# Adding the experts' results in the order of their loads, and storing the output by two tiles from within the last stage

**Profile.** How to read it: one execution, slowest core, us unless ns; L and a number is a source line. 1 busy time by engine, 2 the same in 40 slices (tenths; PEclk the granted TensorE clock), 3 DMA queues, 4 the chain that set the end, 5 groups by cost and what they waited for, 6 DMA issues and landing times. The chain is left out here.

```text
span 4464.1 us, 78710 instructions
## 1 busy us (share of the span) xinstructions
PE 3717.4 (83%) x30590; PEld 2361.6 (53%) x30590; DVE 2981.2 (67%) x5212; ACT 1912.4 (43%) x3750; POOL 1316.7 (29%) x1289
## 2 busy tenths in 40 slices
PE   6999999929999999999969999997757996666574
PEld 4544444417778778777734444444533453444452
DVE  4799999965555555555457766766327885999632
ACT  3655555514444444444425555555213453222221
POOL 2344444445555555555410000000233000000023
PEclk8999999969999999999979999997778897888777
DMA  3555555544444444444253443431225332111123
GB/s 104 187 185 180 180 180 180 163 151 133 127 131 127 126 128 126 124 128 127 71 148 99 105 109 90 111 91 57 72 79 178 92 88 65 59 59 59 57 77 92
DMA packets 504191, 518.44 MB, mean 116 GB/s; under 512 B 291272, under 2 KB 419792, under 8 KB 484112
## 3 DMA queue, kind: packets, MB, share of 16 engines
q1 hardware_dynamic: 497008, 494.79, 35.9%
q0 software_dynamic: 6816, 18.62, 1.5%
HBM read 334.89 MB, written 178.01 MB: 115 GB/s over the span
## 5 line engine op out<-in xcount | busy, mean ns | idle before, releaser
L2283 ACT ACTIVATE xat_ex<-xat_SC 128x1024 f32<-128x1024 f32 (+1 forms) x416 | 426.1, 1024 | 392.3 <-PE xat_SC L2194 376.9
L1058 DVE SCALAR_TENSOR_TENSOR gdn_f_cv<-gdn_f_PJ,gdn_f_cw,gdn_f_cv 128x510 f32<-128x510 f32 (+2 forms) x768 | 523.9, 737 | 62.0 <-ACT gdn_f_cv L1010 61.9
L946 PE MATMUL gdn_f_PJ<-gdn_f_wq,gdn_xnT 128*64 128x256 f32 x4096 | 486.6, 385 | 48.7 <-DVE gdn_f_cv L1058 35.3
L946 PEld LDWEIGHTS gdn_f_PJ<-gdn_f_wq,gdn_xnT 128*64 128x64 f32 x4096 | 278.3, 137 | 302.4 <-DVE gdn_f_cv L1058 102.5
L2343 DVE TENSOR_SCALAR xat_ex<-xat_ex,xat_high 128x1024 f32<-128x1024 f32 (+1 forms) x416 | 308.2, 750 | 156.0 <-ACT xat_ex L2283 153.9
L1010 ACT ACTIVATE gdn_f_cv<-gdn_f_PJ,gdn_f_cw 128x512 f32<-128x512 f32 x256 | 175.7, 686 | 324.0 <-PE gdn_f_PJ L946 324.0
L2215 PE MATMUL xat_PV<-xat_ex,xat_vv 128*17 128x256 f32 (+1 forms) x3328 | 278.5, 409 | 26.7 <-DVE xat_ex L2343 26.6
L2194 PE MATMUL xat_SC<-xat_qst,xat_kst 96*128 96x256 bf16 (+1 forms) x1664 | 269.5, 287 | 31.1 <-DMA xat_kst<-xat_k_parts 30.9
L2194 PEld LDWEIGHTS xat_SC<-xat_qst,xat_kst 96*128 96x128 bf16 (+1 forms) x1664 | 149.8, 102 | 200.1 <-issue 129.6
L957 PE MATMUL gdn_f_ZB<-gdn_f_wz,gdn_xnT 128*128 128x512 f32 x512 | 253.9, 618 | 0.0
L1485 PE MATMUL gdn_m_bank<-gdn_m_wo,gdn_m_ogT 128*128 128x256 f32 x1024 | 252.1, 390 | 0.7 <-ACT gdn_m_ogT L1592 0.7
(11 more groups left out here) (373 smaller groups left out, 8318.5 us busy)
## 6 DMA issues: line engine op xcount, KB each, us to landing
gdn_kqv_d<-gdn_f_kqv SPq DMA_DIRECT2D x64, 1024.0 KB, 7.2
gdn_m_kqv<-gdn_kqv_d SPq DMA_DIRECT2D x64, 1024.0 KB, 5.2
xat_kst<-xat_k_parts SPq DMA_DIRECT2D x144, 256.0 KB, 5.0
gdn_sz_d<-gdn_f_sz SPq DMA_DIRECT2D x64, 512.0 KB, 3.6
gdn_m_gcb<-gdn_gc_rows SPq DMA_DIRECT2D x128, 256.0 KB, 4.2
gdn_m_sz<-gdn_sz_d SPq DMA_DIRECT2D x64, 512.0 KB, 3.5
xat_k_parts<-xat_parts SPq DMA_DIRECT2D x24, 768.0 KB, 3.6
gdn_f_wq<-in_gdn_wq SPq DMA_DIRECT2D x8, 1536.0 KB, 7.4
```

What stands on the lines that cost most here:

```text
L946: mm = pe.matmul(PJ[q % NPJ][64 * m:64 * m + 64, k, :], xnT[:, kt, t0:t0 + 64], wq[:, g % 2, kt, which, m * T:(m + 1) * T], start=(kt == 0 ...
L1058: ins_ = dve.scalar_tensor_tensor(out=cv[:, q % NPJ, :, s:T], in0=PJ[q % NPJ][:, :, 0:T - s], scalar=cw[:, g, e, j:j + 1], in1=cv[:, q % N ...
L2283: act.activation(ex[0:r, g % NE_, :, :], SC[g % 2][0:r, :, :], ACT.Exp, scale=0.25).then_inc(exped, 1)
```

**Timings so far.**

| | before |
|---|---|
| median of three runs | 4460.29 us |
| lowest and highest | 4459.57 and 4462.38 us |
| time of the profiled execution | 4465.82 us |
| its span | 4464.1 us |
| VectorE busy over the span | 2981.2 us (67%) |
| GpSimd busy over the span | 1316.7 us (29%) |
| SPq issue of the store of x to out | x1, 2048.0 KB, 7.5 us to landing |

**Task.**

```
x = x + L0_attn(layernorm(x))
x = x + L0_xattn(layernorm(x), ctx)
x = x + L0_ffn(layernorm(x))        # here the sum is done first
x = x + L1_attn(layernorm(x))
x = x + L1_xattn(layernorm(x), ctx)
x = x + L1_ffn(layernorm(x))        # and here
return x

# L0_ffn (L1_ffn has other weights, the same shape of work)
probs = softmax(x @ Wr)
topk_w, topk_idx = top_k(probs, 2)
topk_w = topk_w / sum(topk_w)
for i in range(8):
    w_i = sum(topk_w * (topk_idx == i))
    output += w_i * ((silu(x @ Wg[i]) * (x @ Wu[i])) @ Wd[i])
```

**Change tried.** The adds go in the order of the list ADDS, and the gathers are issued in the same order: slot 0 of two tiles, slot 1 of the same two, then the next two tiles. This holds in both expert stages. In the last stage SyncE waits, after each four adds, and stores two tiles of x (256 KB) to the output; the separate storing stage is left out. The code of the sum itself is the same.

```diff
+        x_added, x_stored = sem("x_added"), sem("x_stored")
+        ADDS = [(t, k) for t0 in range(0, TILES, 2) for k in range(SLOTS) for t in (t0, t0 + 1)]
...
-                for t in range(TILES):
-                    for k in range(SLOTS):
-                        i = SLOTS * t + k
-                        pool.indirect_dma_start(yg[:, i, :], None, ys_d,
-                                                bass.IndirectOffsetOnAxis(ap=where[:, k, t:t + 1], axis=0)).then_inc(gathered[i], 16)
+                for t, k in ADDS:
+                    i = SLOTS * t + k
+                    pool.indirect_dma_start(yg[:, i, :], None, ys_d,
+                                            bass.IndirectOffsetOnAxis(ap=where[:, k, t:t + 1], axis=0)).then_inc(gathered[i], 16)
...
+                if out is not None:
+                    flat = out.rearrange("b (s p) d -> p (b s) d", p=P)
+                    for t in range(0, TILES, 2):
+                        sp.wait_ge(x_added, SLOTS * (t + 2))
+                        sp.dma_start(flat[:, t:t + 2, :], x_sb[:, t:t + 2, :]).then_inc(x_stored, 16)
+                    sp.wait_ge(x_stored, 16 * (TILES // 2))
...
-                for k in range(SLOTS):
-                    for t in range(TILES):
-                        i = SLOTS * t + k
-                        dve.wait_ge(gathered[i], 16)
-                        if k:
-                            dve.wait_ge(x_added, t + 1)
-                        dve.scalar_tensor_tensor(out=x_sb[:, t, :], in0=yg[:, i, :], scalar=weight[:, k, t:t + 1],
-                                                 in1=x_sb[:, t, :], op0=ALU.mult, op1=ALU.add).then_inc(x_added, 1)
+                for n, (t, k) in enumerate(ADDS):
+                    i = SLOTS * t + k
+                    dve.wait_ge(gathered[i], 16)
+                    if k:
+                        dve.wait_ge(x_added, ADDS.index((t, 0)) + 1)
+                    dve.scalar_tensor_tensor(out=x_sb[:, t, :], in0=yg[:, i, :], scalar=weight[:, k, t:t + 1],
+                                             in1=x_sb[:, t, :], op0=ALU.mult, op1=ALU.add).then_inc(x_added, 1)
...
-                  "ffn1": lambda: ffn(nc, "ffn1", c, x_sb, ins, 1, lists)}
+                  "ffn1": lambda: ffn(nc, "ffn1", c, x_sb, ins, 1, lists, out)}
...
-        with phase_semaphores(nc, c):
-            store_x(nc, x_sb, out, sem)
+        if phases[-1] != "ffn1":
+            with phase_semaphores(nc, c):
+                store_x(nc, x_sb, out, sem)
```

More of the change, by code:

```diff
@@ L523, in _, with sorted_experts @@
                 after(dve.tensor_reduce(weight[:, :, :], wpart[:, :, :, :], AX.X, ALU.add))
-def sorted_experts(nc, name, c, x_sb, where, weight, owner, token, wgu, wdn, w_loaded, func, rows_d, ys_d):
+def sorted_experts(nc, name, c, x_sb, where, weight, owner, token, wgu, wdn, w_loaded, func, rows_d, ys_d, out):
     with ExitStack() as ctx:
@@ L547, in sorted_experts @@
         gathered = [sem(f"gathered{k}") for k in range(SLOTS * TILES)]
-        x_added = sem("x_added")
+        x_added, x_stored = sem("x_added"), sem("x_stored")
+        ADDS = [(t, k) for t0 in range(0, TILES, 2) for k in range(SLOTS) for t in (t0, t0 + 1)]
         with nc.Block() as block:
@@ L673, in _, with ffn @@
                 copy_y(STILES - 1)
-                for k in range(SLOTS):
-                    for t in range(TILES):
-                        i = SLOTS * t + k
-                        dve.wait_ge(gathered[i], 16)
-                        if k:
-                            dve.wait_ge(x_added, t + 1)
-                        dve.scalar_tensor_tensor(out=x_sb[:, t, :], in0=yg[:, i, :], scalar=weight[:, k, t:t + 1],
-                                                 in1=x_sb[:, t, :], op0=ALU.mult, op1=ALU.add).then_inc(x_added, 1)
+                for n, (t, k) in enumerate(ADDS):
[5 more added lines that the diff above has]
+                                             in1=x_sb[:, t, :], op0=ALU.mult, op1=ALU.add).then_inc(x_added, 1)
                 dve.wait_ge(x_added, SLOTS * TILES)
-def ffn(nc, name, c, x_sb, ins, layer, lists):
+def ffn(nc, name, c, x_sb, ins, layer, lists, out=None):
     with ExitStack() as ctx:
@@ L709, in ffn @@
         sorted_experts(nc, name + "_ex", c, x_sb, where, weight, owner, token, wgu, wdn, w_loaded,
-                       ACT.Gelu_apprx_tanh if layer else ACT.Silu, rows_d, ys_d)
+                       ACT.Gelu_apprx_tanh if layer else ACT.Silu, rows_d, ys_d, out)
 HV, HK, DH = 32, 16, 128
```

**Estimate beforehand.** GpSimd's gather issues, one each 1.25 us, were taken to set the pace at each expert stage's end. Savings of 5.1 (last stage's adds) + 5.1 (layer 0) + 6.5 (store and end) = 16.7 us gave 4443.6 us, range 4440.5 to 4447.5.

**Outcome.** New time over old: 0.9966, so close to no change.

| | before | after |
|---|---|---|
| median of 10 runs each | 4460.62 us | 4444.88 us |
| lowest and highest | 4457.1 and 4465.7 us | 4439.06 and 4455.72 us |
| time of the profiled execution | 4465.82 us | 4439.06 us |
| its span | 4464.1 us | 4437.3 us |

The changed kernel takes 0.9966 of the time of before, with a 95% interval of 0.9957 to 0.9976: 15 us less, between 11 and 19 us.

The account below looks back on a forecast made before the run.

Parts of the forecast that it names:

- The adds: End of the last expert stage: only one add follows the last gather, so the adds end 5.1 us earlier.
- Layer 0, 5.1 us "in full": Layer 0's expert stage: the same seventeen adds with a barrier behind them, so another 5.1 us, in full.
- The store, parts of 256 KB under the gathers: Last stage: seven of eight store parts go out while gathers run; the last 256 KB takes an estimated 2.3 us.
- From the last add to the end, 3.2 us in place of 9.7: Kernel's end: 0.1 us wait, 2.3 us store and the final 0.8 us remain, 6.5 us less.
- Pace and contention: Expert stages: GpSimd keeps issuing a gather each 1.25 us; VectorE's sixteen further adds beside the gathers cost nothing.
- The strongest way to a slower kernel: Expert stages: stores delay gathers (16.1 us), adds slow GpSimd's issues (15.4 us per stage); end near 4475 us; slower: chance 0.02.

**Why the prediction came out as it did.**

The prediction summed 16.7 us to 4443.6 us, in a range of 4440.5 to 4447.5 us, and the kernel took 4444.88 us. The main cause of the gain is the end of the kernel: the output is stored in parts while the gathers still run, and no adds are owed after the last gather, which makes the stretch from the last stage's first gather to the end 10.0 us shorter. The total is well met, but the sum under it is not: of the 16.7 us only 11.4 us are found where the prediction put them. By these alone the kernel would take about 4449.2 us, outside the range; that the median fell inside it is in part luck.

**The adds.** Said: with the order of the loads, the adds of each stage end 5.1 us earlier. Right: they end 42.0 us after the first gather instead of 47.1 us in layer 0, and 42.2 us in layer 1, where stores run beside the gathers (4.9 us earlier).

**Layer 0, 5.1 us "in full".** This step failed. The prediction took the last add for what ends the stage, since before the change it did. The stretch from first gather to next stage shrank from 48.5 to 47.0 us, only 1.4 us. GpSimd's drain, the instruction that closes its program in the stage, ends 5.9 us after its last gather issue; before the change it was 1.5 us ahead of the adds, now it comes 3.6 us behind them. Three runs show it: six further operations of 2.46 us in all on VectorE behind the last add left the stretch at 47.0 us; three further gathers that nobody adds made it 50.7 us with the last add in its place; and with GpSimd made to wait for the last gather first, the drain still took 5.9 us and the stretch became 49.0 us. With the order alone changed and the 2 MB store kept, that stretch was 47.0 us as well. The row was there to be seen in the kernel before: the drain's record of 20.85 us from 3323.1 us, in the instructions of the block's own line, which a timeline of busy operations leaves out.

**The store, parts of 256 KB under the gathers.** Right: the last part took 2.1 us from issue to landing, 2.3 were estimated; parts among gathers took 2.8 us. With the store in parts and the old order of gathers and adds, the last stage had 50.6 us from first gather to end in place of 56.8 us.

**From the last add to the end, 3.2 us in place of 9.7.** Mis-sized: 4.5 us. SyncE was done with its store at 4435.2 us, but GpSimd's drain ended at 4436.15 us, 1 us later. The 0.8 us behind it became 1.2 us: clearing the semaphores of a whole expert stage takes 478 ns, that of the old storing stage took 44 ns. Layer 1 gave 10.0 us instead of 11.6 us.

**Pace and contention.** Right: the gathers were issued each 1.25 us, the last 38.8 us after the first, before and after. The strongest way to a slower kernel, gathers held up by stores and adds, cost 0.2 us of landing time (2.9 us in place of 2.7).

**What made the total fit.** The two stretches that hold the change gave 10.0 us at the kernel's end and 1.4 us in layer 0. The medians fell by 15.7 us (interval 11 to 19 us), so 11.4 us lie at the near edge of it, and some 4 us are not located. Stages ahead of the changed lines vary: the same changed kernel had 2216.3 us in its first stage in one profile and 2224.2 us in another. One such place lies behind the first changed stage. Layer 1's cross-attention, whose instructions are the same, took 472.2 us before and 469.8 us after. Its start tells the two apart: in the 15 us that begin 20 us into the stage, TensorE was granted 0.89 of its full clock before and 0.97 after. The run with the old order and the store in parts was at 471.9 us and 0.89, those with the new order at 469.8 to 470.1 us and 0.97 to 0.99. The run with the new order and six further VectorE operations was again at 472.3 us and 0.89, so it is not shown that these 2 us or so belong to the change. The medians and means of the partial changes don't settle it either. With only the order changed the median fell by 3.7 us and the mean by 5.9 us where its stretches gave 3.2 us; with only the store changed they fell by 5.1 and 6.3 us where its stretches gave 6.2 us. The prediction had no term for these 4 us; its overestimate of 5.3 us stood in their place.

**What to carry to other kernels.**

Work that is moved out of a stage's tail uncovers whatever ends next, so look at the last instruction of every engine in the stage, the sequencers' drains and semaphore rows too, and not only at the busy one. Here GpSimd's program ended 5.9 us after its last issue, with 71 gathers in its block; adds and stores that fit in that time are free. What could shorten the stage further is fewer or earlier gathers, and by the estimate below also a block of their own for the 39 gathers of x; neither was tried. A gain of a few tenths of a per cent is to be read from the stretch in which it is made: two profiles of the same kernel differed by 11 us elsewhere, and the one with less time at TensorE's lower clock was the shorter.

**What the runs showed of the hardware.**

- GpSimd's drain at the end of a block with 71 gathers (39 of x, 32 of results) took 5.85 and 5.94 us where GpSimd had waited for the last gather to land. Without that wait it ended 5.86 us after the last issue in six profiles, with 74 gathers 6.11 us after it. That gives an estimated 0.083 us for each gather of the block, and nothing fixed; it rests on these two counts alone.
- In every other block of the kernel before, GpSimd's drain ended 0.07 us after its last operation. A drain's record can begin long before its own work: two of these records are 10.2 and 13.9 us long, and of the 20.85 us recorded in the expert stages some 15 us were gathers still being issued (12 of 1.25 us).
- Stores of 256 KB took 2.2 us from issue to landing each when issued every 0.8 us with no gathers beside them, and 2.8 us (median) among gathers.
